# Moving V of the last three row groups, and the products with the probabilities, among the FFN products

### What does this kernel compute?

```python
# x: (2048, 512)   H = 512, I = 1792, d = 128, int4 weights with one scale per 128 inputs
xn = layernorm(x)
q, k, v = split(xn @ Wqkv + bqkv)                    # 128 columns each
s = softmax(q @ k.T / sqrt(128)) @ v @ Wo + bo
ffn = (silu(xn @ Wg.T) * (xn @ Wu.T)) @ Wd.T         # W[o, i] = q[o, i] * s[o, i // 128]
out = x + s * silu(ffn)
```

### Which lines change?

TensorE projects V only for the first two row groups where it did. V of the third group is projected within score steps 2 to 5, V of the fourth and fifth behind every second pair of the last FFN products. The products with V start at score step 6, two follow between the four y pairs, and the last four come behind FFN pairs 11, 13, 19 and 21 (counted from the first of the main ones). All eight steps' probabilities are kept, so that GpSimd no longer waits for a product with V. V keeps one PSUM bank for good, so the scores have four banks and the FFN five. ScalarE and VectorE take the copies of V, the drains of early pairs, the lower halves of x, and the end of the attention at other places of their lists; on ScalarE the drains of early pairs 0 and 4 come ahead of the last two `xn_hi` of their group. No arithmetic is added or removed.

```diff
...
 P_RING = 4
-S_RING = 5
-PV_LAG = 4
+S_RING = 4
 H_RING = 3
...
 G_RING = 3
-F_RING = 6
+F_RING = 5
 WARM = 80
...
 MAIN = 2
+PV_AFTER = (11, 13, 19, 21)
...
         p32 = sb("p32", [P, P_RING, 2, OWN], F32)
-        p16 = sb("p16", [P, P_RING, 2, 2, OWN], F16)
+        p16 = sb("p16", [P, KP, 2, 2, OWN], F16)
         inv_sum = sb("inv_sum", [P, QT], F32)
...
         k_ps, v_ps, max_ps, q_ps = bank[2], bank[3], bank[4:6], bank[6]
-        score_ps, o_ps, tail_ps = bank[0:S_RING], bank[6], bank[7]
+        score_ps, o_ps, tail_ps = (bank[0], bank[1], bank[2], bank[4]), bank[6], bank[7]
         turned_ps, spread_ps = bank[5][:, 0:P], bank[5][:, P:P + 4]
-        ffn_ps = (bank[3], bank[4], bank[0], bank[1], bank[2], bank[5])
+        ffn_ps = (bank[0], bank[1], bank[2], bank[4], bank[5])
...
                 pool.wait_ge(s["exp_done"], kp + 1)
-                if kp >= P_RING:
-                    pool.wait_ge(s["pv_product"], kp - P_RING + 1)
-                nc.gpsimd.tensor_scalar(p16[:, kp % P_RING, 0], p32[:, kp % P_RING], 1.0, 0.0,
+                nc.gpsimd.tensor_scalar(p16[:, kp, 0], p32[:, kp % P_RING], 1.0, 0.0,
                                         ALU.mult, ALU.add).then_inc(s["p_hi_ready"], 1)
...
                 store_k32(c - 1)
-                if c == 4:
-                    drain_early(3)
-                xn_hi_group(c, 2, 4)
                 if c == 3:
...
                 if c == 4:
+                    drain_early(3)
                     drain_early(4)
+                xn_hi_group(c, 2, 4)
                 if c + 1 < NG:
                     normalise(ACT_NORMALISES[c + 1])
-                store_v(c - 1)
+                if c == 2:
+                    store_v(1)
                 store_k_hi(c)
...
             nc.scalar.activation(act_warm[:], ident[:, 0:1], ACT.Exp)
-            store_v(NG - 1)
             drain_early(11)
...
                     drain_early(15)
-                if kp >= KP - 3:
-                    drain_early(EARLY + kp - (KP - 3))
+                if kp == 6:
+                    store_v(2)
                 if kp == 5:
...
-            drain_early(AHEAD - 1)
+            for pair in range(EARLY, AHEAD):
+                drain_early(pair)
...
                         h_hi(u - 1)
+                    if n == 8 and u == MAIN + 1:
+                        store_v(4)
+                    if n == 8 and u == MAIN + 2:
+                        o_hi()
                     if n == 8 and u == u_last:
...
                 if u == MAIN:
-                    o_hi()
+                    store_v(3)
                 if u == u_last:
...
             xn_lo(3, 2, 4)
+            accumulate_early(1)
             reduce_scores(1)
-            accumulate_early(1)
-            split_v(2)
             accumulate_early(2)
+            xn_lo(4, 0, 2)
             reduce_scores(2)
-            xn_lo(4)
             accumulate_early(5)
-            split_v(3)
+            xn_lo(4, 2, 4)
             accumulate_early(6)
...
                                  ).then_inc(s["wo_absmax_ready"], 1)
+            accumulate_early(9)
             reduce_scores(4)
...
-            accumulate_early(9)
             accumulate_early(10)
             make_h(0)
-            split_v(4)
             for kp in range(KP):
...
                 dve.wait_ge(s["p_hi_ready"], kp + 1)
-                nc.vector.tensor_tensor(p16[:, kp % P_RING, 1], p32[:, kp % P_RING],
-                                        p16[:, kp % P_RING, 0], ALU.subtract
+                nc.vector.tensor_tensor(p16[:, kp, 1], p32[:, kp % P_RING],
+                                        p16[:, kp, 0], ALU.subtract
                                         ).then_inc(s["p_lo_ready"], 1)
...
                     nc.vector.reduce_max(wo_max[:], turned_ps[0:1, :], AX_X).then_inc(s["wo_max_ready"], 1)
-                if kp == 3:
+                if kp == 4:
                     fit_wo()
...
                     wo_lo()
+                if kp == 7:
+                    split_v(2)
...
                 for n, item in enumerate(i for i in FFN_STEPS[u] if drained_by_vector(i)):
-                    if u == MAIN and n == 5:
+                    if u == MAIN + 2 and n == 4:
                         normalise_o()
...
                     if u == MAIN + 1 and n == 0:
+                        split_v(3)
+                    if u == MAIN + 1 and n == 8:
+                        split_v(4)
+                    if u == MAIN + 2 and n == 8:
                         split_o()
...
                     transpose_xn(t)
-                if c == 4:
-                    early_product(3)
-                project_v(c - 1, behind[:len(behind) // 2])
+                if c == 2:
+                    project_v(c - 1, behind[:len(behind) // 2])
                 if c == 3:
                     early_product(0)
+                    early_product(1)
                 if c == 4:
                     early_product(4)
+                    early_product(5)
                 for t in ahead[at_once:]:
                     transpose_xn(t)
-                project_v(c - 1, behind[len(behind) // 2:])
                 if c == 2:
+                    project_v(c - 1, behind[len(behind) // 2:])
                     max_scores(0)
-                if c == 3:
-                    early_product(1)
-                if c == 4:
-                    early_product(5)
-                project_k(c)
                 if c == 3:
...
                     early_product(6)
+                project_k(c)
+                if c == 3:
+                    early_product(3)
+                if c == 4:
+                    early_product(7)
                 max_scores(c - 1)
-            project_v(NG - 1, tiles_of(NG - 1)[:2])
-            early_product(7)
+            early_product(8)
+            early_product(9)
             max_scores(NG - 1)
-            early_product(8)
-            project_v(NG - 1, tiles_of(NG - 1)[2:])
-            early_product(9)
+            early_product(10)
...
                 if kp == 3:
-                    pe.wait_ge(s["v_lo_ready"], NG)
-                if kp == 4:
                     pe.wait_ge(s["max_reduced"], QT * NG)
...
                     pe.wait_ge(s["v_ones_ready"], 2)
-                    pe.wait_ge(s["v_lo_ready"], NG)
                     wait_for_pair(EARLY - 1)
+                pe.wait_ge(s["v_lo_ready"], group_of(2 * kp + 1) + 1)
                 pe.wait_ge(s["p_lo_ready"], kp + 1)
...
                             last = nc.tensor.matmul(o_ps[:, qt * (D + 1):(qt + 1) * (D + 1)],
-                                                    p16[:, kp % P_RING, w, b, qt * P:(qt + 1) * P],
+                                                    p16[:, kp, w, b, qt * P:(qt + 1) * P],
                                                     v16[:, a, 2 * kp + b, :],
...
                 scores(kp)
-                early_product(10 + kp)
+                early_product(11 + kp)
             for kp in range(KP):
...
                     turn_wo_absmax()
-                if kp < 3:
-                    early_product(13 + kp)
-                if kp >= KP - 3:
-                    early_product(EARLY + kp - (KP - 3))
-                if kp == PV_LAG:
+                if kp < 2:
+                    early_product(14 + kp)
+                elif kp < 6:
+                    project_v(2, tiles_of(2)[kp - 2:kp - 1])
+                else:
+                    weighted_values(kp - 6)
+                if kp == 4:
                     spread_wo_absmax()
-                if kp >= PV_LAG:
-                    weighted_values(kp - PV_LAG)
-
-            made = 2 * AHEAD
-            for kp in range(KP - PV_LAG, KP):
-                weighted_values(kp)
-                if kp == KP - PV_LAG:
-                    early_product(AHEAD - 1)
-                if kp < KP - 1:
-                    ffn_product(FFN_ITEMS[made])
-                    ffn_product(FFN_ITEMS[made + 1])
-                    made += 2
-            for n, item in enumerate(FFN_ITEMS):
-                if n >= made:
+
+            for pair in range(EARLY, AHEAD):
+                early_product(pair)
+                if pair < EARLY + 2:
+                    weighted_values(2 + pair - EARLY)
+
+            for pair in range(AHEAD, len(FFN_ITEMS) // 2):
+                for item in early(pair):
                     ffn_product(item)
-                if n == 2 * AHEAD + 17:
+                at = pair - AHEAD
+                if at % 2 == 0 and at < 16:
+                    c = 3 + at // 8
+                    project_v(c, tiles_of(c)[at // 2 % 4:at // 2 % 4 + 1])
+                if at in PV_AFTER:
+                    weighted_values(4 + PV_AFTER.index(at))
+                if at == 26:
                     transpose_o()
-                if n == 2 * AHEAD + 27:
+                if at == 33:
                     attention_out()
...
```

### What does the profiler show before the change?

One profiled execution on the slowest core, in us unless ns is written; L12 is line 12 of the kernel. 1 busy time (PEld: TensorE's weight loads), 2 busy tenths in 40 slices (PEclk: granted clock), 3 DMA queues, 4 the chain that ended last, 5 costly groups with the idle time before them and its releaser, 6 DMA issues. The chain is left out here.

```text
span 126.8 us, 2768 instructions; the slowest of 8 cores (124.1 to 126.8 us)
## 1 busy us (share of the span) xinstructions
PE 98.5 (78%) x964; PEld 81.1 (64%) x964; DVE 99.8 (79%) x219; ACT 78.9 (62%) x164; POOL 81.2 (64%) x90
## 2 busy tenths in 40 slices
PE   6921995779899999999799998889959597734600
PEld 6911883658398598589589797678838476522300
DVE  0037693999898685598579789988899999999772
ACT  4002343849377477369995777979969596747720
POOL 6006389779929225070489979955959698688490
PEclk9997579999999999999999999999999999998595
DMA  1999999999999999950000000000000000000004
GB/s 54 186 283 288 342 272 210 239 217 183 165 167 166 178 193 162 193 109 9 0 0 5 0 0 0 0 5 3 0 0 5 0 3 0 0 0 0 5 3 165
DMA packets 6302, 12.07 MB, mean 95 GB/s; under 512 B 272, under 2 KB 2960, under 8 KB 6160
## 3 DMA queue, kind: packets, MB, share of 16 engines
q0 software_dynamic: 2256, 5.51, 27.1%
q1 hardware_dynamic: 3088, 5.24, 14.5%
q10 hardware_dynamic: 944, 1.14, 3.3%
HBM read 16.87 MB, written 0.52 MB: 137 GB/s over the span
## 5 line engine op out<-in xcount | busy, mean ns | idle before, releaser
L370 POOL TENSOR_TENSOR ysum<-ysum,y_part 128x1024 f32<-128x1024 f32 (+1 forms) x13 | 26.9, 2073 | 3.6 <-ACT y_part L523 2.7
L1111 PE MATMUL bank<-xnT,gate 128*128 128x256 f16 x112 | 21.4, 272 | 5.5 <-DVE u L757 4.6
L757 DVE SCALAR_TENSOR_TENSOR g<-bank,gate_dq,g 128x256 f32<-128x256 f32 x36 | 17.2, 477 | 5.5 <-PE bank L1111 3.6
L1111 PE MATMUL bank<-xnT,up 128*128 128x256 f16 x112 | 21.4, 272 | 0.0
L1111 PE MATMUL bank<-h,down 128*128 128x256 f16 x112 | 17.2, 288 | 4.5 <-DVE u L757 2.0
L523 ACT ACTIVATE y_part<-bank,down_dq 128x256 f32<-128x256 f32 x44 | 18.0, 479 | 3.4 <-PE bank L1111 3.4
L757 DVE SCALAR_TENSOR_TENSOR u<-bank,up_dq,u 128x256 f32<-128x256 f32 x36 | 17.0, 473 | 0.0
L681 DVE BATCH_NORM_STATS2 bn<-x_rows 128x6 f32<-128x512 f32 x16 | 10.1, 679 | 8.3 <-DMA x_rows<-x 8.3
L1111 PEld LDWEIGHTS bank<-h,down 128*128 128x128 f16 x112 | 11.0, 102 | 7.9 <-DVE u L757 2.9
L1111 PEld LDWEIGHTS bank<-xnT,gate 128*128 128x128 f16 x112 | 10.1, 98 | 8.7 <-DVE u L757 5.9
L1017 PE MATMUL bank<-xnT,wqkv 128*128 128x256 f16 (+1 forms) x72 | 12.7, 326 | 2.6 <-POOL wqkv L326 1.7
(11 more groups left out here) (122 smaller groups left out, 211.6 us busy)
## 6 DMA issues: line engine op xcount, KB each, us to landing
x_rows<-x SPq DMA_DIRECT2D x3, 1024.0 KB, 18.7
down<-down_q POOLq DMA_DIRECT2D x1, 1792.0 KB, 39.7
gate<-gate_q POOLq DMA_DIRECT2D x1, 1280.0 KB, 23.8
up<-up_q POOLq DMA_DIRECT2D x1, 1280.0 KB, 30.0
x_rows<-x SPq DMA_DIRECT2D x2, 512.0 KB, 9.3
wqkv<-wqkv ACTq DMA_DIRECT2D x1, 768.0 KB, 10.1
x_res<-xT SPq DMA_DIRECT2D x1, 512.0 KB, 28.2
gate<-gate_q POOLq DMA_DIRECT2D x1, 512.0 KB, 13.0
```

The costliest lines, as they stand in the source:

```text
L370: nc.gpsimd.tensor_tensor(ysum[:, js[0]:], ysum[:, js[0]:], y_part[:, tile % Y_RING, js[0]:], ALU.add).then_inc(s["y_added"], 1)
L757: nc.vector.scalar_tensor_tensor(dst, ffn_out(item), scale, dst, ALU.mult, ALU.add).then_inc(s["dve_drained"], 1)
L1111: last = nc.tensor.matmul(ffn_out(item), w, moving, start=(part == 0), stop=(part == 1))
```

### How fast was the old version?

| | |
|---|---|
| time, median of 3 runs | 129.02 us (128.61 to 129.03) |
| the profiled execution's own time | 128.6 us |
| its span, slowest core | 126.8 us (cores 124.1 to 126.8) |
| TensorE matmul busy | 98.5 us, 78% |
| VectorE busy | 99.8 us, 79% |
| ScalarE busy | 78.9 us, 62% |
| GpSimd busy | 81.2 us, 64% |

### What did the forecast say?

It took TensorE (40 to 50 us) and VectorE (100 to 110 us) as limits, with a chain of transposes and halves holding the middle. Terms -0.7 + 1.8 + 1.5 = +2.6 us gave 131.6 us, range 127.0 to 135.5.

### Faster or slower?

Run time went up by 9.7%.

The changed kernel takes 141.43 us (median of four executions, 141.14 to 141.75) against 128.95 us of the kernel before (now four executions too): 1.097 times as long, 95% interval 1.094 to 1.101, or 12.5 us more. The profiled execution took 141.35 us, its longest span is 139.5 us.

The account below looks back on a forecast made before the run.

Parts of the forecast that it names:

- The middle does not close up: Row groups to first score: keys 2.3 us later, against 3.0 us of V no longer behind them; about -0.7 us.
- The score steps stay paced by VectorE: Score steps: VectorE still sets the pace, with eight low halves taking 9.6 us.
- A gap of 1.8 us ahead of VectorE's first FFN pair: Behind the last low half: split, products with V, y pairs and drains come first; +1.8 us, about half the drains.
- In the last stage, two more splits cost 1.5 us: Last stage, which VectorE fills: two more splits of V, 0.74 us each, add 1.5 us.

Follow-up runs that it names:

- both mended: Changed kernel with the row groups' order of before and the copy and split of V of the third group two score steps earlier: 133.69 us, ratio to before 1.035.

### Why the direction was right and the size wrong

The forecast was 131.6 us, 2.6 us slower, with a range from 127.0 to 135.5; the kernel takes 141.43 us, 12.5 us slower. Most of that is idle time of VectorE: from 76 us on it waits 12.0 us for FFN products, 0.4 us before, because these stand in TensorE's list behind moved work that is itself waiting. The largest gain of a single mend came at the third product with V, which waits for the split of V of the third row group: with that copy and split alone made two score steps earlier the kernel took 136.52 us, 4.9 us less.

- *The middle does not close up, because drains come ahead of the high halves: 2.3 us later, against 3.0 us of V that no longer stand behind the last keys, so -0.7 us at the first scores.* Right about the order, wrong about the sum: the first scores came 2.1 us later. Counted from `down_dq`, the last operation on the scales, which takes out the 0.3 us by which this core began later, they came at 19.05 us before; at 16.94 us with V out and the order of before; at 19.21 us with V out and the new order, on the three cores with a full clock; and at 20.89 us on the other five. So the order cost 2.3 us, as worked out, V gave 2.1 instead of 3.0, and a term of 1.7 us was missing: the clock. Before, TensorE was busy for 11.00 of the 11 us between 36 and 47 us. Now it stood 0.54, 0.92 and 1.12 us within 4 us, and on five cores, the slowest among them, the granted clock fell from its level of 2.4 to that of 1.2 GHz: twelve matmuls took 4.45 instead of 2.75 us. The Trainium skill (TensorE: Matmul & The Clock Gate, "Part 1: The HAM clock gate") says that the throttled state is the default and that activity releases it; these five cores agree, at the two levels named, while the three others kept the clock through the same waits. Taking V out is not enough for it: with the order of before and V still out, the same matmuls took 2.76 us on all eight cores, and the kernel 137.79 us, 3.6 us less.
- *The score steps stay paced by VectorE.* Half right. From the first Exp to the end of the last low half it took 13.0 instead of 14.8 us, since the eight low halves took 7.2 instead of 9.6 us. Nearly all of that is the last one, 0.68 instead of 2.83 us: before, GpSimd added y at the same time. That gave back most of the delay of the row groups: the last low half ended only 0.5 us later than before.
- *A gap of 1.8 us ahead of VectorE's first FFN pair.* The step that failed worst. The gap is 6.13 us, and the first drain comes 7.4 us later than before. The forecast named the split and the y pairs, but priced the gap as half of the drains' 3.8 us. The path is another one: last low half, split of V (0.74 us), two products with V, four y pairs, first FFN pairs, all on TensorE in that order, after TensorE had stood for 2.85 us and then at half the clock. With the split earlier the gap is 2.14 us.
- *In the last stage, two more splits cost 1.5 us.* Too small: from the first FFN drain on VectorE lost 5.6 us, not 1.5. The forecast took TensorE's idle time there (3.2 us between 100 and 110 us) as room for the moved work. But the work was put at the front of the stage, where before TensorE had none to spare (7.00 us busy of 7 between 85 and 92 us), and so VectorE was starved: 3.86 us busy of 8 between 92 and 100 us. Just before, TensorE itself stood 1.86 us, since V has one bank and the next tile of V waits until a split has read it. Without V of the last two groups (projections, copies and splits left out) this stage took 38.6 instead of 42.7 us on the cores that kept the clock, 4.1 us less; with V in its old place and only the products with V late, it took 38.4 us there, 1.3 more than the 37.1 before. Together that is 5.4 of the 5.6 us.

How the 12.5 us are made up can be told from the cores that kept the full clock. From `down_dq` to VectorE's first FFN drain:

| | us |
|---|---|
| before | 38.9 |
| changed, both drops of the clock (the slowest core) | 46.0 |
| changed, TensorE's idle stretches filled with products that nobody reads, no drop | 42.8 |
| changed, split of the third group earlier, no drop | 39.7 |
| changed, order of the row groups as before, no drop | 40.9 |
| changed, both mended | 38.0 |

So ahead of that drain the two drops of the clock cost 3.2 us, the wait for the split 3.0 and the row groups' order 1.8, while V out of the row groups, with the later products, gave back 1.0. Behind it V among the FFN pairs cost 4.1 us, and the late products with V and the smaller rings of banks 1.3. That adds to 12.4.

The times of whole runs put these pieces otherwise, because a mend can take a drop of the clock away or bring one: 4.9 us for the split and 3.6 us for the order each hold one drop of some 1.6 us that went; 2.55 us for V of the last two groups (138.88 us) is less than 4.1, and the 3.0 us that stayed over the kernel before with only the products with V late (131.89 us) are more than 1.3, because in both runs the slowest core had a drop of its own, of 1.6 us, in the last stage. With both orders mended the kernel took 133.69 us, so that takes back 7.7 of the 12.5 us.

The halved clock follows on the waits, but it has a price of its own: with products of ones that nobody reads in the two idle stretches, which shorten no wait, the kernel took 138.37 us, 3.1 us less. The other 9.4 us are not this clock.

What stays open is why the same waits dropped the clock on some cores and not on others, and how the last 1.3 us divide between the late products with V, the fifth score bank and the sixth FFN bank; these were not changed one by one.

### What carries over to other kernels?

Work that one engine does beside its main path can be part of what keeps it fed and at its full clock; before it is moved, look at what the engine will do in its place. Work moved to a stage where the engine idles on average must fit where it idles: at the head of that stage it delays the engine that paces it. In a list that is worked off in order, the price of a wait is not its own length but that of all that stands behind it, so follow the list to the first product that the pacing engine needs. And where the time is that of the slowest core, compare the other cores too before a difference of times is put down to the edit: here a drop of the clock on some of them hid or added 1.6 us.

### What did the runs show of the hardware?

The clock stayed at its full level where TensorE was given work without use: 92 products of ones, 5.6 us of TensorE, made the kernel 3.1 us faster. The granted clock of the slowest core was 1.00 instead of 0.84 from 36 to 47 us, and 1.00 instead of 0.79 from 77 to 85 us.

The same waits do not drop the clock on every core. In one execution of the changed kernel TensorE stood 0.54, 0.92 and 1.12 us within 4 us on cores 0 and 5 alike; then twelve matmuls of 512 columns took 2.76 us on core 0 and 4.45 us on core 5.

An operation of VectorE on two operands in SBUF can take longer beside an addition on GpSimd. The product of silu and up of the fifth pair of tiles (`h`, 128x512) took 2.37 us before and 0.68 us after. The timeline of before, where GpSimd adds y:

```profile
95.39 4.84 POOL L370 TENSOR_TENSOR ysum<-ysum,y_part 128x1024 f32<-128x1024 f32 x2
...
98.42 2.37 DVE L769 TENSOR_TENSOR h<-silu,u 128x512 f32<-128x512 f32 x1
```

And that of after, where GpSimd is idle from 112.52 to 114.52 us:

```profile
107.66 4.86 POOL L370 TENSOR_TENSOR ysum<-ysum,y_part 128x1024 f32<-128x1024 f32 x2
...
112.62 0.68 DVE L771 TENSOR_TENSOR h<-silu,u 128x512 f32<-128x512 f32 x1
...
114.52 1.17 POOL L376 TENSOR_TENSOR h<-h 128x512 f16<-128x512 f32 x1 [2.00 <-ACT h L538]
```

The Trainium skill (SBUF — State Buffer, "Who interferes with whom") says that an operation of VectorE with two inputs in SBUF contends with a GpSimd operation that reads SBUF; the durations here agree, 2.37 against 0.68 us. So VectorE's busy time could fall by 4.4 us in a kernel that became slower: the eight low halves of the probabilities and the six products `h` of 512 columns took 13.0 us after and 19.1 before, for the same arithmetic.
